# Routed up products with stationary weights and staged expert weights, in a two-layer mixture kernel

## The diff under test

In both mixtures the up product is computed turned: a block of 128 x 128 weights is the stationary operand and the 128 rows of x stream, so that the product leaves TensorE as the down product wants it. `turn_h`, its PSUM banks and VectorE's copies go. As the stationary operand has to lie at a fixed address, each expert's up weights are first copied from SBUF to a fixed buffer: in the first mixture by two DMAs of SyncE for each item (512 KB each) into one buffer, each half refilled when TensorE has finished with it; in the second by two ScalarE copies for each pair, into two buffers, two pairs ahead. In the first mixture the GELU now reads the up product's banks and writes two buffers in turn. In the second the rows of x are turned two pairs ahead, and the weighted sums of the first half are spread differently over the pairs, the last of them done behind the loop.

```diff
-    h = work[:, 1536:2560]
-    hT = work[:, 2560:3584].rearrange("p (m c) -> p m c", m=FB)
+    hT = work[:, 1536:3584].rearrange("p (b m c) -> p b m c", b=2, m=FB)
+    staged_up = xTf
...
+            def stage_up(u):
+                e = sp.value_load(ids[0:1, u:u + 1], min_val=0, max_val=E - 1)
+                for n in range(2):
+                    if u:
+                        sp.wait_ge(up_ready, 2 * (u - 1) + n + 1)
+                    sp.dma_start(staged_up[:, :, 512 * n:512 * n + 512],
+                                 W.up[:, ds(e, 1), :, 512 * n:512 * n + 512].rearrange("p o k c -> p (o k) c")
+                                 ).then_inc(staged[n], 16)
+
+            sp.wait_ge(G.up_in, G.UP_LOADS)
+            sp.wait_ge(G.up_late, G.LATE_LOADS)
+            sp.wait_ge(ids_ready, 1)
+            sp.wait_ge(sh_up, FB * EARLY)
+            for u in range(N):
+                stage_up(u)
...
             def gelu(u):
                 e = act.value_load(ids[0:1, u:u + 1], min_val=0, max_val=E - 1)
-                if u:
-                    act.wait_ge(dn_done, u)
+                if u >= 2:
+                    act.wait_ge(dn_ready, u - 1)
                 for m in range(FB):
                     if m % 4 == 0:
-                        act.wait_ge(tr_ready, 2 * u + m // 4 + 1)
-                    if m == 0 and u:
-                        act.wait_ge(dn_ready, u)
-                    last = act.activation(hT[:, m, :], bank[:, TB_ + m // 4, (m % 4) * P:(m % 4 + 1) * P], ACT.Gelu,
+                        act.wait_ge(up_ready, 2 * u + m // 4 + 1)
+                    last = act.activation(hT[:, u % 2, m, :], bank[:, UB + m // 4, (m % 4) * P:(m % 4 + 1) * P], ACT.Gelu,
                                           bias=ub[:, ds(e, 1), m])
...
-            def take_up(u):
-                for n in range(2):
-                    dve.wait_ge(up_ready, 2 * u + n + 1)
-                    dve.tensor_copy(h[:, 512 * n:512 * n + 512], bank[:, UB + n, :]).then_inc(up_done, 1)
...
-            def up(u, e):
+            def up(u):
                 pe.wait_ge(xt_done, u + 1)
                 for n in range(2):
+                    pe.wait_ge(staged[n], 16 * (u + 1))
                     if u:
-                        pe.wait_ge(up_done, 2 * u + n - 1)
-                    for kk in range(KD):
-                        mm = pe.matmul(bank[:, UB + n, :], xT[:, u % 2, kk, :],
-                                       W.up[:, ds(e, 1), kk, 512 * n:512 * n + 512].rearrange("p o c -> p (o c)"),
-                                       start=(kk == 0), stop=(kk == KD - 1))
+                        pe.wait_ge(gelu_done, 2 * (u - 1) + n + 1)
+                    for m in range(4):
+                        at = 512 * n + P * m
+                        for kk in range(KD):
+                            mm = pe.matmul(bank[:, UB + n, P * m:P * (m + 1)], staged_up[:, kk, at:at + P], xT[:, u % 2, kk, :],
+                                           start=(kk == 0), stop=(kk == KD - 1))
                     mm.then_inc(up_ready, 1)
-
-            def turn_h(u):
-                for n in range(2):
-                    pe.wait_ge(up_done, 2 * u + n + 1)
-                    if u:
-                        pe.wait_ge(gelu_done, 2 * u + n - 1)
-                    for m in range(4):
-                        mm = pe.transpose(bank[:, TB_ + n, m * P:(m + 1) * P], h[:, 512 * n + m * P:512 * n + (m + 1) * P],
-                                          G.ident_f[:, :])
-                    mm.then_inc(tr_ready, 1)
...
             turn_x(0)
-            mine = expert(0)
-            up(0, mine)
+            up(0)
             turn_x(1)
             for u in range(1, N):
-                last, mine = mine, expert(u)
-                turn_h(u - 1)
-                up(u, mine)
+                last = expert(u - 1)
+                up(u)
                 if u + 1 < N:
                     turn_x(u + 1)
                 else:
                     turn_four(4)
                 down(u - 1, last)
...
+            def stage_up(q):
+                p = q % 2
+                if q in (0, LAST[0]):
+                    act.wait_ge(ids_ready, 1 if q == 0 else 2)
+                if q >= 2:
+                    act.wait_ge(up_ready, q - 1)
+                for i in range(2):
+                    n, u = (2 * q + i) // R, (2 * q + i) % R
+                    e = act.value_load(ids[0:1, n, u:u + 1], min_val=0, max_val=E - 1)
+                    last = act.activation(staged_up[:, p, i, :, :].rearrange("p k f -> p (k f)"),
+                                          w13[:, ds(e, 1), :, :].rearrange("p o k f -> p (o k f)"), ACT.Copy)
+                last.then_inc(staged, 1)
+
             for m in range(2 * FIRST):
                 shared_silu(m)
+            stage_up(0)
+            stage_up(1)
...
+                if q + 2 < N:
+                    stage_up(q + 2)
...
-                    dve.wait_ge(tr_ready, q - 1)
-                tt(h[:, p, :, :], g[:, p, :, :], bank[:, UB + p, :].rearrange("p (i f) -> p i f", i=2)[:, :, F:2 * F],
-                   ALU.mult).then_inc(h_done, 1)
-
-            def take_h(q):
-                p = q % 2
-                dve.wait_ge(tr_ready, q + 1)
-                if q >= 2:
                     dve.wait_ge(dn_ready, q - 1)
-                dve.tensor_copy(hT[:, p, :, :], bank[:, TB_ + p, 0:256].rearrange("p (i r) -> p i r", i=2)
-                                ).then_inc(ht_done, 1)
+                tt(hT[:, p, :, :], g[:, p, :, :], bank[:, UB + p, :].rearrange("p (i s c) -> p i s c", i=2, s=2)[:, :, 1, :],
+                   ALU.mult).then_inc(ht_done, 1)
...
+            take_x(1)
+            FROM = [LAST[0] + 7 + at for at in (0, 3, 5, 8, 11, 13, 15)]
+            when = {FROM[s] + part: (s, part) for s in range(TH - 1) for part in range(2)}
             for q in range(N):
                 product(q)
-                if q + 1 < N:
-                    take_x(q + 1)
-                take_h(q)
-                s, part = (q - FROM) // 2, (q - FROM) % 2
-                if 0 <= s < TH:
+                if q + 2 < N:
+                    take_x(q + 2)
+                if q in when:
...
-            norm(1)
+            for r in range(K):
+                weigh(0, TH - 1, r)
+            measure(TH - 1)
             shared_product(6)
             shared_sum(2)
+            norm(1)
             shared_product(7)
...
-            def up(q, who):
+            def up(q):
                 p = q % 2
                 pe.wait_ge(xt_done, q + 1)
-                if q >= 2:
-                    pe.wait_ge(h_done, q - 1)
-                for i, e in enumerate(who):
-                    for kk in range(KD):
-                        mm = pe.matmul(bank[:, UB + p, 2 * F * i:2 * F * (i + 1)], xT[:, p, i, kk, :],
-                                       w13[:, ds(e, 1), kk, :].rearrange("p o f -> p (o f)"),
-                                       start=(kk == 0), stop=(kk == KD - 1))
-                mm.then_inc(up_ready, 1)
-
-            def turn_h(q):
-                p = q % 2
-                pe.wait_ge(h_done, q + 1)
+                pe.wait_ge(staged, q + 1)
                 if q >= 2:
                     pe.wait_ge(ht_done, q - 1)
                 for i in range(2):
-                    mm = pe.transpose(bank[:, TB_ + p, i * P:(i + 1) * P], h[:, p, i, :], G.ident_f[:, :])
-                mm.then_inc(tr_ready, 1)
+                    for part in range(2):
+                        at = 2 * i + part
+                        for kk in range(KD):
+                            mm = pe.matmul(bank[:, UB + p, P * at:P * (at + 1)], staged_up[:, p, i, kk, F * part:F * (part + 1)],
+                                           xT[:, p, i, kk, :], start=(kk == 0), stop=(kk == KD - 1))
+                mm.then_inc(up_ready, 1)
...
             turn_x(0)
-            old = experts(0)
-            up(0, old)
             turn_x(1)
+            up(0)
+            turn_x(2)
             for q in range(1, N):
-                new = experts(q)
-                turn_h(q - 1)
-                up(q, new)
-                if q + 1 < N:
-                    turn_x(q + 1)
-                down(q - 1, old)
-                old = new
-            turn_h(N - 1)
-            down(N - 1, old)
+                who = experts(q - 1)
+                up(q)
+                if q + 2 < N:
+                    turn_x(q + 2)
+                down(q - 1, who)
+            down(N - 1, experts(N - 1))
```

More of the change, by code:

```diff
@@ L1269, in moe0_stage @@
     bank = ps("bank", [P, 8, 512])
-    UB, TB_, XB, YB = 0, 2, 4, 6
+    UB, XB, YB = 0, 4, 6
     LOGITS, SUMS = 4, 5
@@ L1285, in moe0_stage @@
     xt_ready, xt_done = sem("xt_ready"), sem("xt_done")
-    up_ready, up_done = sem("up_ready"), sem("up_done")
-    tr_ready, gelu_done = sem("tr_ready"), sem("gelu_done")
+    staged, up_ready, gelu_done = [sem(f"staged{n}") for n in range(2)], sem("up_ready"), sem("gelu_done")
```

(59 more changed lines are left out.)

## The computation

```python
# first mixture: T = 2048 rows of 256, 8 experts, 2 per row, width 1024
up = jnp.einsum('th,ehi->tei', xf, up_w) + up_b
hact = jax.nn.gelu(up, approximate=False)
eo = jnp.einsum('tei,eih->teh', hact, down_w) + down_b
combined = jnp.einsum('teh,te->th', eo * 0.1, w)          # w: 2 of 8 experts are not zero
out = (shared + combined) / (max_abs_of_the_row + 1e-06)
# second mixture: 16 experts, 4 per row, width 128
g = jax.nn.silu(jnp.einsum('th,efh->tef', x, w1_e))
u = jnp.einsum('th,efh->tef', x, w3_e)
routed = jnp.einsum('tef,ehf,te->th', g * u, w2_e, combine)
out = routed + shared
```

## Where the time went without the edit

| what | value |
|---|---|
| median of 3 runs (lowest to highest) | 1409.53 us (1407.8 to 1417.59) |
| span of the profiled execution | 1408.3 us |
| mean granted TensorE clock | 0.922 of full speed |
| TensorE matmul, weight load busy | 1216.6 us (86%), 785.1 us (56%) |
| VectorE, ScalarE, GpSimd busy | 709.7, 531.3, 487.5 us |
| up matmuls of the first mixture (L1701), 312 instructions | 140.5 us |
| transposes of its up product (L1712), 312 instructions | 40.7 us |
| VectorE's copies of it (L1522), 78 | 54.0 us |
| up matmuls of the second mixture (L2781), 376 instructions | 95.3 us |
| transposes of its product (L2792), 94 instructions | 18.0 us |

### Its profile

The page is one execution under the profiler, slowest core; times in us unless marked ns, Lnnn a source line. Parts: engine busy times, 40 slices in busy tenths (PEclk is TensorE's granted clock), DMA queues, the critical chain, the costliest instruction groups (busy, mean ns, idle before and its releaser), DMA issues. The chain is left out here.

```text
span 1408.3 us, 22325 instructions
## 1 busy us (share of the span) xinstructions
PE 1216.6 (86%) x6652; PEld 785.1 (56%) x6652; DVE 709.7 (50%) x1924; ACT 531.3 (38%) x999; POOL 487.5 (35%) x924
## 2 busy tenths in 40 slices
PE   7699898999769869999999999996988477999990
PEld 3244444444345438776676766784556346777760
DVE  4666666677165526122222222295875535345755
ACT  1257677777756523123222232322333111222210
POOL 6333332131432320122222222113231377807846
PEclk9589999999989979999999999997997577999995
DMA  3970000000000036101101001124100024646633
GB/s 134 334 277 2 1 0 1 0 0 1 1 0 2 1 115 262 62 30 32 37 31 38 31 34 34 61 75 187 69 1 0 16 95 134 213 151 200 210 124 101
DMA packets 64406, 109.20 MB, mean 78 GB/s; under 512 B 7345, under 2 KB 52658, under 8 KB 61362
## 3 DMA queue, kind: packets, MB, share of 16 engines
q1 hardware_dynamic: 54418, 80.96, 16.6%
q0 software_dynamic: 9888, 27.01, 6.0%
HBM read 65.61 MB, written 42.34 MB: 77 GB/s over the span
## 5 line engine op out<-in xcount | busy, mean ns | idle before, releaser
L1394 ACT ACTIVATE f_work<-f_bank,f_ub 128x128 f32<-128x128 f32 x312 | 85.1, 383 | 241.3 <-DVE f_work L1530 221.5
L494 ACT ACTIVATE att_PT<-att_ST 128x1024 f32<-128x1024 f32 (+1 forms) x192 | 147.8, 808 | 65.1 <-PE att_ST L608 33.9
L527 DVE CUSTOM_DVE_ANT_0 att_junk<-att_RB,att_causal_q 128x128 f32<-128x128 f32 (+3 forms) x256 | 120.9, 488 | 59.5 <-PE att_RB L590 47.8
L590 PE MATMUL att_RB<-att_kT,att_qT 96*128 96x512 bf16 (+3 forms) x384 | 121.3, 355 | 23.8 <-DVE att_mx L527 7.8
L1721 PE MATMUL f_bank<-wd_down,f_work 128*128 x624 | 141.2, 379 | 0.5 <-ACT f_work L1394 0.5
L1701 PE MATMUL f_bank<-wu_up,f_work 128*128 x312 | 140.5, 593 | 0.7 <-DVE f_work L1516 0.7
L1721 PEld LDWEIGHTS f_bank<-wd_down,f_work 128*128 128x128 f32 x624 | 115.5, 190 | 14.8 <-issue 0.7
L1343 POOL DMA_INDIRECT Yd<-f_work,f_inv x39 | 38.6, 990 | 236.4 <-DVE f_work L1530 236.4
L1522 DVE COPY f_work<-f_bank 128x512 f32<-128x512 f32 x78 | 54.0, 692 | 120.2 <-PE f_bank L1701 120.2
L605 PE MATMUL att_ST<-att_qT,att_kT 128*128 128x512 bf16 (+3 forms) x384 | 101.3, 329 | 2.9 <-ACT att_PT L494 1.5
L2781 PE MATMUL f_bank<-w_w,f_xT 128*128 x376 | 95.3, 397 | 8.0 <-DVE f_xT L2630 3.9
(11 more groups left out here) (459 smaller groups left out, 2331.1 us busy)
## 6 DMA issues: line engine op xcount, KB each, us to landing
Xd<-g_zero SPq DMA_DIRECT2D x1, 12032.0 KB, 38.4
f_xin<-Xd SPq DMA_DIRECT2D x47, 256.0 KB
Yd<-f_yo SPq DMA_DIRECT2D x47, 256.0 KB
wu_up<-up_w SPq DMA_DIRECT2D x9, 1024.0 KB, 14.8
wd_down<-down_w SPq DMA_DIRECT2D x9, 1024.0 KB, 18.5
w_w<-w SPq DMA_DIRECT2D x6, 768.0 KB, 9.6
wu_up<-Yd SPq DMA_DIRECT2D x16, 256.0 KB, 7.3
w_w<-w SPq DMA_DIRECT2D x1, 2304.0 KB, 17.1
```

The source lines that it names most:

```text
L494: act.activation(buf[:, :, 0:w], ST[:, 2 * (k % 2):2 * (k % 2) + 2, 0:w], ACT.Exp, scale=float(HD) ** -0.5).then_inc(exp_done, 1)
L527: dve.tensor_tensor_reduce(junk[:, k % RING, 0:w], RB[:, bank, 0:w], G.causal_q[:, 512 - w:512], 1.0, LOWEST, ALU.add, ALU.max, to).then_i ...
L590: pe.matmul(RB[:, bank, 0:w], qT[1 - p][0:MROW, r, t * P:(t + 1) * P], kT[1 - p][0:MROW, 512 * c:512 * c + w], start=True, stop=True).then ...
L1394: last = act.activation(hT[:, m, :], bank[:, TB_ + m // 4, (m % 4) * P:(m % 4 + 1) * P], ACT.Gelu, bias=ub[:, ds(e, 1), m])
```

## Forecast, written ahead of the run

The prediction took TensorE to bound both mixtures. It summed 31 us from the first and 21 us from the second, less 5 us given back, to about 47 us saved: 1363 us, range 1345 to 1396.

## Timing with the edit

The kernel now needs 1.6% less time.

| | median of the runs (lowest to highest) | profiled span | ratio to before, 95% interval |
|---|---|---|---|
| before, timed beside the change | 1411.62 us (1407.8 to 1417.59) | 1408.3 us | |
| changed | 1388.88 us (1388.3 to 1392.34) | 1387.4 us | 0.9844 (0.9805 to 0.9884) |

A forecast was written before the change was run, and what follows sets the result against it.

The forecast's parts named there:

- Faster: Whole kernel: faster by over 1%, chance 0.80; within 1% 0.08, slower by over 1% 0.12.
- the first mixture's size: First mixture: 39 items each save about 0.8 us of TensorE's time, 31 us in all.
- 128-column streams with a weight load each: Up product: 32 loads and streams keep pace, a load about 0.106 us at full clock; up stays near 3.5 us.
- SyncE's staging, the open term: First mixture: each 512 KB half must land within about 5.4 us; estimated at 1.7 us plus an unknown start-up.
- the rival: First mixture: halves land in 7.3 us, an item takes 9.0 us, kernel ends near 1433 us; no separate chance given.
- The second mixture, 47 pairs x about 0.45 us: Second mixture: removing h's transposes and the wait behind them saves about 0.45 us a pair, 21 us in all.
- ScalarE's two copies per pair fit its idle time: Second mixture: ScalarE's two staging copies per pair should fit its idle time; no size given.
- GpSimd would give 5 us back: Second half's scatters and gathers on GpSimd do not speed up; 5 us of the second mixture's 21 us is lost.

## Review

### Why half of the expected gain came

The main cause is in the second mixture: the change turns the rows of x two pairs ahead instead of one, but SyncE still issued each load behind the store of the result five pairs earlier. By a count of pairs in the trace, once the loop was running, a load had 8.3 us until its rows were turned in the kernel before, and 2.9 to 5.0 us in the changed one. Late loads stretched the mean pair to 3.53 us where 3.09 was possible. Of these some 20 us over 46 pairs, some 8 lie ahead of the late turns of x, and some 11 between the down product and the next up product, where TensorE's reads of the expert numbers came too late because they stand behind the turn. With the loads issued two pairs earlier, and nothing else edited, the loop of 47 pairs fell from 170.0 to 151.1 us and the kernel to 1369.7 us, ratio 0.9694 against 0.9844 for the change as made.

- **Faster, and the first mixture's size: right.** The prediction gave 39 items x about 0.8 us, 31 us. An item took 7.25 us instead of 7.98, the loop became 27.2 us shorter, and a kernel with the first mixture alone changed took 1386.6 us, 28.0 us less than before. The term was a little too large because the up product went from 3.43 to 3.57 us.
- **128-column streams with a weight load each: right.** The prediction expected 32 loads and streams to keep pace, near 3.5 us. They ran at 0.112 us each, 3.57 us for an item.
- **SyncE's staging, the open term: it held.** Each 512 KB half of an expert's up weights had to be copied to its fixed buffer within 5.4 us and lands in 3.3; the rival, a landing in 7.3 us like the 256 KB loads of the kernel before, did not occur. That the stationary operand has to lie at a fixed address is the ground that was given for these copies; no kernel here shows it. In the Trainium skill (DMA: Bandwidth & Descriptors, "Anatomy of one DMA - SWDGE (gpsimd) path") a fit for GpSimd's DMAs, 2.0 us plus bytes / 436e3, gives an estimate of 3.2 us for 512 KB; SyncE's 3.3 us agrees.
- **The second mixture, 47 pairs x about 0.45 us: the step that failed.** The prediction took the cycle of TensorE's own work as the period, with the 0.49 us of transposes and waiting taken off nearly whole. That period exists: 3.09 us against 3.61 before. But it holds only if x is there, and the prediction did not follow the turns of x, which the diff moves one pair further ahead, back to the loads that feed them. The loop became 6.9 us shorter, not 21; with the loads earlier it became 25.8 us shorter.
- **ScalarE's two copies per pair fit its idle time: right.** With the loads early and the copies in place the pairs ran steadily at 3.09 us, ScalarE busy for 97 of 151 us.
- **GpSimd would give 5 us back: right engine, wrong mechanism.** The prediction meant the pace of scatters and gathers. What came was an order: the change moved the weighing of one block behind the loop, GpSimd's reciprocals waited for it, and the final gathers stood behind them. The tail, from the last down product to the end, grew by 9.9 us to 67.6; with those reciprocals put behind the first eight gathers it was 59.7 us long. That edit alone gave a kernel of 1384.5 us, too near the change to be told apart by time alone. On top of the earlier loads it gave nothing measurable (1366.5 against 1369.7 us, a tail of 66.5): with the loop shorter, a drain in GpSimd's program, recorded with 8.84 us, ended 9 us behind the last down product and held the gathers in turn.

The five stretches add up: +2.4 - 27.2 + 0.9 - 6.9 + 9.9 = -20.9 us, which is 1387.4 less 1408.3. The forecast's 31 + 21 - 5 became 27.2 + 6.9 - 9.9; the 2.4 and 0.9 us in stretches that it left out are too small to be told from the spread of the runs. The first mixture's gain thus carries the whole change. With the first mixture alone changed the kernel's ratio to the one before was 0.9802, with both 0.9844, the same within the error.

### What to carry to other kernels

When a change makes one engine consume earlier, follow that operand back to its transfer and count how many steps remain between issue and use: a queue that works in order ties a load to whatever is issued before it. Here the four buffers of x were enough, as the faster kernel kept them and changed only the order of loads and stores. The table of waits does not price this: it put 3.8 us of TensorE's time down to the loads of x, while issuing them earlier gave 19 us in the loop. When work is moved behind a loop, look through the other engines' programs for what stands behind a wait on it. Where the profile names no releaser for a pause, or one that the program's order rules out, ask the trace for the sequencer's records at the lines in between.

### What the runs showed of the hardware

- A float32 matmul instruction of 128 columns that has its own weight load ran at 0.112 us an instruction at granted clock 1.00, back to back for 32, although each load is recorded with 192 ns. The same columns in 8 instructions took 3.43 us in the kernel before and in these 32 took 3.57, so quartering the stream behind each load cost 4%.
- A late load of x cost more than the wait for it. In the changed kernel the distance from the down product to the next up product grew from 0.87 us to above 1.2 in 17 of 45 pairs. In each of them the up product started 0.17 us after the last record of TensorE's two reads of expert numbers, which together took 1.2 to 1.6 us there and stood behind the late turn of x; the down product between, 0.87 us, is shorter than that. With loads early the reads ended 0.8 us or more ahead of the up product, and the distance was 0.87 in all. No kernel without the reads was run.
- GpSimd's drain behind the first half's gathers took 8.84 us in all six kernels. It cost nothing while the loop outlasted it; with the loads early and the reciprocals late GpSimd stood still for 8.56 us between a reciprocal and its next gather, at the drain and just behind it, and the profile named no releaser.
